# First attention of a two-layer perceiver: the latents' keys of both batches as one block-diagonal matrix, Q, K and V of the latents in one product, and another order of the products with V

## The diff under test

The latent keys of a tile's two batches become one set of 128 keys; each row of scores has 256 columns, of which the other batch's 64 are set to -1e30 through the mask product. The transposed probabilities fill the whole bank. V of the latents stays as it leaves one product of 384 columns, and one product per head multiplies it for both batches. The products with V then alternate between the heads, that is between the output partitions 0 to 63 and 64 to 127.

```diff
-NK0 = M + S
+NK0 = 2 * M
...
-                    nc.scalar.activation(pT0[s][:, 0:2 * P], T3_ps[:, 0:2 * P], ID)
-                    nc.scalar.activation(pT0[s][0:S, 2 * P:4 * P], T3_ps[0:S, 2 * P:4 * P], ID).then_inc(a_pTs, 1)
+                    nc.scalar.activation(pT0[s], T3_ps[:, :], ID).then_inc(a_pTs, 1)
...
-                    v.tensor_copy(qkl[c % 4][:, 0:256], QL_ps[:, 0:256])
-                    v.tensor_copy(qkl[c % 4][0:S, 256:512], QL_ps[0:S, 256:512]).then_inc(a_raw, 1)
+                    v.tensor_copy(qkl[c % 4][:, 0:384], QL_ps[:, 0:384]).then_inc(a_raw, 1)
...
-                    v.tensor_scalar(mneg[:, :], mask_sb[:, :], -1.0, -NEG, ADD, MUL).then_inc(mask_ready, 1)
+                    v.tensor_scalar(mneg[:, :, 0:M], mask_sb[:, :].rearrange("p (t k) -> p t k", k=M), -1.0, -NEG, ADD, MUL)
+                    v.tensor_scalar(mneg[:, :, M:NK0], sel2_sb[:, :].unsqueeze(1).to_broadcast([2, TILES, P]), -1.0, -NEG,
+                                    ADD, MUL).then_inc(mask_ready, 1)
...
-                        nc.tensor.transpose(T3_ps[:, h * P:(h + 1) * P], p0[s][:, h, 0:M], ident_ap)
-                        ins = nc.tensor.transpose(T3_ps[0:S, (2 + h) * P:(3 + h) * P], p0[s][:, h, M:NK0], ident_ap)
+                        for i in range(2):
+                            ins = nc.tensor.transpose(T3_ps[:, (2 * i + h) * P:(2 * i + h + 1) * P],
+                                                      p0[s][:, h, i * M:(i + 1) * M], ident_ap)
...
-                        mm(S0_ps[:, h, 0:M], sel2_sb[:, :], mneg[:, bass.ds((u - 3) * M, M)], start=True,
+                        mm(S0_ps[:, h, 0:NK0], sel2_sb[:, :], mneg[:, bass.ds(u - 3, 1), :], start=True,
                            stop=False, skip_group_check=True)
...
-                            ins = mm(S0_ps[tok, h, M:NK0], qT0[q][d, tok], kT0[q][d, tok],
+                            ins = mm(S0_ps[tok, h, M + b * S:M + (b + 1) * S], qT0[q][d, tok], kT0[q][d, tok],
                                      start=False, stop=True, skip_group_check=True)
...
-                        d = slice(h * HD0, (h + 1) * HD0)
-                        for b in range(2):
-                            tok = slice(b * S, (b + 1) * S)
-                            mm(OY_ps[d, tok], kvc[c % 4][:, b, P + h * HD0:P + (h + 1) * HD0],
-                               pT0[s][:, h * P + b * S:h * P + (b + 1) * S], start=True, stop=False)
-                            ins = mm(OY_ps[d, tok], qkl[c % 4][0:S, 256 + b * P + h * HD0:256 + b * P + (h + 1) * HD0],
-                                     pT0[s][0:S, (2 + h) * P + b * S:(2 + h) * P + (b + 1) * S], start=False, stop=True)
+                        mm(OY_ps[h * HD0:(h + 1) * HD0, 0:P], qkl[c % 4][:, 256 + h * HD0:256 + (h + 1) * HD0],
+                           pT0[s][:, (2 + h) * P:(3 + h) * P], start=True, stop=False, skip_group_check=True)
+                    for b in range(2):
+                        for h in range(2):
+                            ins = mm(OY_ps[h * HD0:(h + 1) * HD0, b * S:(b + 1) * S],
+                                     kvc[c % 4][:, b, P + h * HD0:P + (h + 1) * HD0],
+                                     pT0[s][:, h * P + b * S:h * P + (b + 1) * S], start=False, stop=True,
+                                     skip_group_check=True)
...
-                    mm(QL_ps[:, 0:256], lnT[s], wqkv0[:, 0:256], start=True, stop=True)
-                    for b in range(2):
-                        ins = mm(QL_ps[0:S, 256 + b * P:256 + (b + 1) * P], lnT[s][:, b * S:(b + 1) * S],
-                                 wqkv0[:, 256:384], start=True, stop=True)
-                    ins.then_inc(a_proj, 1)
+                    mm(QL_ps[:, 0:384], lnT[s], wqkv0[:, :], start=True, stop=True).then_inc(a_proj, 1)
```

More of the change, by code:

```diff
@@ L104, in perceiver_kernel @@
         mask_sb = sb("mask_sb", [2, TILES * M], U8)
-        mneg = sb("mneg", [2, TILES * M], BF16)
+        mneg = sb("mneg", [2, TILES, NK0], BF16)
         wkv0 = sb("wkv0", [CC, 2 * C])
```

## What the kernel has to compute

```python
xn = layernorm(x, ln_x_g, ln_x_b)             # context, 128 x 96 for each batch
ln = layernorm(latents, ln_l_g, ln_l_b)       # latents, 64 x 128 for each batch
q = ln @ Wq.T
kv = jnp.concatenate([xn @ Wkv.T, ln @ Wlkv.T], axis=1)     # 128 + 64 keys
k, v = (kv[..., :INNER], kv[..., INNER:])
...                                           # split heads, rmsnorm of q and k
attn = jnp.einsum('bhid,bhjd->bhij', qn, kn)
attn = jnp.where(full_mask[:, None, None, :], attn, -jnp.finfo(attn.dtype).max)
attn = jax.nn.softmax(attn, axis=-1)
out = jnp.einsum('bhij,bhjd->bhid', attn, v)
out = out.transpose(0, 2, 1, 3).reshape(b, m, INNER)
return out @ Wo.T + bo
```

## Where the time went without the edit

| what | before |
|---|---|
| median of 3 runs | 1485.47 us |
| span of the profiled execution | 1482.7 us |
| TensorE busy (whole span) | 1392.3 us, 94% |
| VectorE busy | 863.3 us, 58% |
| ScalarE busy | 675.3 us, 46% |
| GpSimd busy | 477.1 us, 32% |
| lines L1140 and L1142 (products with V), busy | 43.1 and 42.7 us |
| L797, the mask made once for all tiles (2x4096 elements) | 2.27 us |

### Profiler output for the unedited kernel

How to read it: one execution, slowest core, us unless ns; L and a number is a source line. 1 busy time by engine, 2 the same in 40 slices (tenths; PEclk the granted TensorE clock), 3 DMA queues, 4 the chain that set the end, 5 groups by cost and what they waited for, 6 DMA issues and landing times.

```text
span 1482.7 us, 30705 instructions
## 1 busy us (share of the span) xinstructions
PE 1392.3 (94%) x10851; PEld 1220.0 (82%) x10851; DVE 863.3 (58%) x2353; ACT 675.3 (46%) x1531; POOL 477.1 (32%) x426
## 2 busy tenths in 40 slices
PE   2799999786999999999999999999998799999998
PEld 1577777564669999999999999999997688888887
DVE  6677776586435666666674444444444555555555
ACT  1355555243215666666665444444443233333332
POOL 3655555410024445444463534444350000000000
PEclk9899999796999999999999999999996699999999
DMA  8000000000000000000000000000000000000000
GB/s 287 1 1 0 0 0 1 1 1 0 1 0 11 10 11 8 11 11 8 11 4 2 1 0 0 0 0 0 0 1 1 1 8 7 7 7 7 7 0 15
DMA packets 9148, 16.32 MB, mean 11 GB/s; under 512 B 1873, under 2 KB 6402, under 8 KB 8716
## 3 DMA queue, kind: packets, MB, share of 16 engines
q1 hardware_dynamic: 9100, 15.69, 3.1%
HBM read 13.58 MB, written 2.10 MB: 11 GB/s over the span
## 4 chain that ended last, share of the span: by engine, by line
PE 86%; DVE 9%; issue 1%; POOL 1%; ACT 1%; DMA 0%; DVEq 0%; SPq 0%; ACTq 0%; POOLq 0%
PE wide L1271 16%; PE bank L1301 10%; PE bank L1307 9%; PE wide L1403 8%; PE bank L1394 4%; PE bank L1396 4%; PE bank L1395 4%; PE bank L1324 2%; PE wide L1249 2%; PE bank L1140 2%; PE bank L1352 2%; PE bank L1142 2%; PE wide L1152 2%; DVE big L788 1%; PE wide L1268 1%
## 5 line engine op out<-in xcount | busy, mean ns | idle before, releaser
L483 POOL TENSOR_TENSOR big<-xT,hm_sb 128x1024 f32<-128x1024 f32 x128 | 240.7, 1902 | 331.0 <-ACT xT L609 155.4
L1307 PEld LDWEIGHTS bank<-vaug,probsT 128*128 128x128 f32 (+1 forms) x2048 | 299.4, 200 | 0.0
L1307 PE MATMUL bank<-vaug,probsT 128*128 128x17 f32 (+1 forms) x2048 | 295.8, 225 | 0.0
L1301 PE MATMUL bank<-id_sb,probs 128*128 128x128 f32 (+1 forms) x1024 | 288.9, 299 | 0.6 <-ACT probs L617 0.5
L941 DVE TENSOR_REDUCE sm<-wide 128x8 f32<-128x1024 f32 (+1 forms) x128 | 123.2, 962 | 224.0 <-PE wide L1271 223.9
L1271 PE MATMUL wide<-kT,big 128*128 128x128 f32 (+1 forms) x2048 | 252.9, 277 | 0.0
L1271 PEld LDWEIGHTS wide<-kT,big 128*128 128x128 f32 x2048 | 238.8, 192 | 13.7 <-issue 13.7
L634 ACT ACTIVATE probsT<-bank 128x512 f32<-128x512 f32 (+1 forms) x256 | 152.2, 595 | 149.9 <-PE bank L1301 149.9
L1301 PEld LDWEIGHTS bank<-id_sb,probs 128*128 128x128 f32 (+1 forms) x1024 | 176.6, 173 | 6.2 <-issue 5.5
L672 ACT ACTIVATE probs<-bank,cols_sb 128x512 f32<-128x512 f32 x128 | 87.9, 687 | 199.5 <-PE bank L1396 199.5
L1035 DVE SCALAR_TENSOR_TENSOR probs<-bank,cols_sb,probs 128x512 f32<-128x512 f32 x128 | 96.1, 751 | 140.9 <-ACT probs L672 140.9
(11 more groups left out here) (222 smaller groups left out, 2290.3 us busy)
## 6 DMA issues: line engine op xcount, KB each, us to landing
ctx_sb<-in_ctx SPq DMA_DIRECT2D x4, 768.0 KB, 9.0
ctxT_s<-in_ctxT SPq DMA_DIRECT2D x32, 96.0 KB, 1.9
x_sb<-in_x SPq DMA_DIRECT2D x4, 512.0 KB, 7.3
out<-x_sb SPq DMA_DIRECT2D x8, 256.0 KB, 2.0
wgu<-in_w_gate SPq DMA_DIRECT2D x1, 1024.0 KB
wgu<-in_w_up SPq DMA_DIRECT2D x1, 1024.0 KB
wdown<-in_w_down SPq DMA_DIRECT2D x1, 1024.0 KB
wqkv<-in_w_qkv SPq DMA_DIRECT2D x3, 192.0 KB
```

Source lines behind the costliest of these rows:

```text
L483: nc.gpsimd.tensor_tensor(big[par][:, b, :, :], xT[par][:, 256 + b * S:256 + (b + 1) * S].unsqueeze(1).to_broadcast([P, 2 * HP, S]), sprea ...
L1301: ins = nc.tensor.transpose(T_ps[h // 4][0:keys, h % 4 * P:(h % 4 + 1) * P], probs[1 - b][:, h, 0:keys], ident_ap)
L1307: ins = mm(O_ps[:, h * 17:(h + 1) * 17], probsT[b][0:keys, h, :], vaug[(c - 2) // 2 % 2][0:keys, b, h, :], start=True, stop=True)
```

## Timing with the edit

The kernel now needs 2.9% less time.

The changed kernel took 1441.2 us in the median (1436.88 to 1442.71) against 1483.9 us for the kernel before on the same chip; the ratio is 0.9708, with a 95% interval of 0.969 to 0.9726: about 43 us, or 2.9%, less. The profiled execution has a span of 1440.2 us.

A forecast was written before the change was run, and what follows sets the result against it. TensorE bounded the old first-stage turn (6.73 us), VectorE the new (5.3 us): 1.4 us less over some 27 turns is 38 us, less about 2 us for the mask, 36 us, giving 1449 us, range 1432 to 1468.

The forecast's parts named there:

- its largest term: First stage, products with V: twelve instructions alternating between column halves take about 0.7 us, not 2.06, 1.35 us less a turn.
- TensorE sets the turn of 6.73 us before: First stage's full pipeline, old kernel: TensorE busy 160.10 of 162 us over 24 turns; VectorE waits 1.61 us a turn.
- The products with V fall to about 0.7 us, because they alternate between the column halves: First stage: twelve remaining instructions take about 0.7 us, like the second stage's alternating scores, 0.69 us for sixteen.
- If alternation buys nothing, 1463 us: Fallback for the first stage's products with V: a turn still about 5.9 us, 1463 us in all.
- Q, K and V in one product saves 0.4 us: Latents' projections, first stage: one product of 384 columns takes about 0.7 us in place of 1.11.
- TensorE's turn falls to about 5.1 us: First stage: 6.73 us less 1.35 and 0.4, plus some 0.15 for the wider mask product and transposes.
- The two savings: TensorE's first-stage turn: 1.35 us from the products with V, 0.4 us from one product for Q, K and V.
- VectorE then sets the turn: First stage, changed kernel: VectorE's stream of 5.11 us, adjusted, outlasts TensorE's turn of about 5.1 us.
- Its turn is 5.3 us: VectorE, first stage: 5.11 us, less some 0.1 by the single copy, plus some 0.3 by 256 columns for 192.
- The second half of the mask costs 2 us during the ramp: Ramp, where VectorE leads: the mask's second half adds about 2 us to the kernel.
- The clock might fall to 1.2 GHz in the first stage, since TensorE would idle in every turn, and the kernel take 1530 us: Strongest slower case: some 8.5 us a turn, about 45 us more over 27 turns; slower by over 0.3% had chance 0.09.
- Nothing changes in later stages: Stages after the first: no change in time expected.

## Review

### Why the prediction came true, and where its reason was wrong

The main cause of the 43 us is the products with V, which account for some 36 us of them. In the kernel before each pair of TensorE instructions that contracted 128 rows (context keys) was followed by a pair that contracted 64 (the latents' keys), eight groups in a turn, and each group took 0.26 us. In the changed kernel the latents' keys of both batches form 128 rows, so no change of rows is left among these products: 0.60 us in place of 2.06. That the change of rows costs the time is shown by two orders of the old sixteen instructions. Grouped by rows, they took 0.77 us and the kernel 1447.9 us, which is 36 us less; with as many changes of rows as before but the column halves alternating, they took 2.06 us and the kernel 1483.7 us, as before. (In both of these orders parts of the sums are overwritten. An order of the old instructions that keeps the sums whole, with four groups and the heads alternating, took 1455.5 us.)

The forecast was 1449 us, in a range of 1432 to 1468; the kernel took 1441.2 us. That its largest term came out is luck: the change orders the products by heads and removes the changes of rows at once, and the prediction reckoned with the wrong one of the two. Point by point:

- *TensorE sets the turn of 6.73 us before.* Right in the main: TensorE also waited 0.2 us in each turn for VectorE's scaling L788, which its busy time of 160.10 us in 162 hides. Taking TensorE's time away took the turn down, and 23 turns went from 154.81 us (74.75 to 229.56) to 115.59 us (71.23 to 186.82), 39.2 us of the whole.
- *The products with V fall to about 0.7 us, because they alternate between the column halves.* The size was nearly right (0.60), the reason wrong. This is the step that failed. It was drawn from the second stage's scores, which take 0.69 us for sixteen such instructions and do alternate; but they also all contract 128 rows, and the comparison credited the halves with what the rows did. With all of head 0's products before all of head 1's, the changed kernel took 1438.3 us, no slower, and its products 0.87 us. The alternation is worth 0.27 us on TensorE, less than the 0.31 us that TensorE had to spare in the new turn.
- *If alternation buys nothing, 1463 us.* Wrong for the same reason: it bought nothing in time, and without it the kernel took 1438.3 us.
- *Q, K and V in one product saves 0.4 us.* It took 0.64 us in place of 1.11, so 0.47 us.
- *TensorE's turn falls to about 5.1 us.* Its own work fell further, to 4.71 us: with the product for Q, K and V done twice TensorE was busy for 80.00 of 80 us, and the turn was 5.36 us, 0.65 of it the second product. The two savings were 0.11 and 0.07 us larger than forecast, the wider mask and transposes added 0.11 us and not 0.15, and the wait of 0.2 us for L788 is gone.
- *VectorE then sets the turn.* Right. It has no wait listed, and in the 20 turns from 80 to 180 us TensorE waits for it 20 times before one instruction and 15 times before another; doing the 0.65 us product twice lengthened the turn by only 0.34 us.
- *Its turn is 5.3 us.* It is 5.02, a mis-sized term worth 0.28 us in each of 23 turns, 6.4 us of the 8 us by which the time came out below the forecast; another 1.6 us is the kernel before, which took 1483.9 us beside the changed one and 1485.47 in the forecast. The copy and its successor begin 0.47 us apart where two copies took 102.45 - 101.78 = 0.67 (0.20 less, 0.1 was forecast). The wider maximum costs 0.13 us and the wider scaling 0.07, together 0.20, where 0.3 was forecast. And the old stream was counted to the end of its last row, about 0.1 us after the point at which the next instruction can begin: L772 of the changed kernel starts at 151.55 and lasts 0.62, and the copy begins at 152.08.
- *The second half of the mask costs 2 us during the ramp.* It took 1.21 us (two partitions of 4096 bfloat16 in both input and output; the first half, from bytes, 2.27 us). Around it the ramp ended 0.95 us later; the two turns after it, at the lower clock, were 4.5 us shorter together.
- *The clock might fall to 1.2 GHz in the first stage, since TensorE would idle in every turn, and the kernel take 1530 us.* It did not in the full pipeline: it is 1.00 from 71.23 to 186.82 us, though VectorE leads. In the last turns it was lower: the 38 us up to the second stage had 0.87 before and 0.74 after. TensorE was busy for 33.3 of those 38 us before and for 26.1 after. The whole stretch after the 23 turns gained 0.2 us (44.54 to 44.31 us) though its products are shorter too: in the changed kernel TensorE has six gaps of 1.15 to 3.0 us in it, all of them waits for VectorE, where the kernel before has two, and after the first gap of 3.0 us a transpose took 0.47 us in place of 0.27. So in these last turns what was feared came in part; how much of the lost gain is the clock's and how much the gaps', and what made the gaps, was not tried.
- *Nothing changes in later stages.* Right: from the start of the second stage to the end were 1208.6 us before and 1209.1 after.

Removing 1.71 us of 6.73 a turn needed both parts. With the rows grouped alone TensorE still set the turn, 5.45 us; the rest, to 5.02, has the single product in it and stops at VectorE's stream. The wait that ends last has moved to VectorE, and taking one scaling from VectorE, 0.26 us of its stream, brought only 0.05 us, since its scaling L783 then met the GpSimd instruction L416 and grew from 0.41 to 0.64 us. L416 comes behind a GpSimd instruction of 1.65 us (L424) that itself waits for an earlier instruction of VectorE (L757); the scaling taken out stands between that one and L783, so L783 came earlier and L416 did not.

The Trainium skill has the rule that would have named the cause: "TensorEngine Tiling (Array Packing)", section "Key Properties", says that changing the tiling mode, and not just the tile, drains TensorE. The trace agrees that a change between 128 and 64 rows costs time, and adds the price here: a group takes at least 0.26 us before the next change, with two instructions or with four.

### What to carry to other kernels

When TensorE does small products, look whether neighbours contract different numbers of rows; if a group of two takes as long as a group of four, the change is what is paid for. Ordering them by rows, or padding the short ones to full rows with masked keys, can be worth more than the work it adds; see first that the order keeps the sums whole, for sums open side by side in the same partitions were overwritten here. And when a row of another stage is taken as evidence for a rate, list everything in which that row differs from the one at hand, not only what the change is about.

### What was not expected of the hardware

- A group of products with 64 moving columns took 0.257 us for two instructions and 0.263 us for four when the neighbouring groups had another number of rows, and 0.39 us for eight.
- Sixteen instructions, eight of 128 rows and then eight of 64, in each eight one head after the other, took 0.77 us, under 0.05 us each, although each weight load is listed at 0.13 us: loads overlap in the same column half too.
- VectorE's scaling of 128x256 float32 took 0.41 us where it began 0.09 us before the end of a GpSimd instruction, 0.64 us where it began 0.10 us after the start of one, and 0.83 us beside a longer one.
